# Who empties the key and query banks: ScalarE alone, VectorE adding in SBUF, with the last attention groups overlapped

## The diff under test

ScalarE now reads each bank twice, once for relu(-z) and once for relu(z), and then runs one exponential over the key row and the query row together. VectorE adds the exponentials and the positive parts of both in one addition in SBUF and reads neither bank. TensorE's wait before a bank is written again is for ScalarE's two readings. The key rows have a ring of three, and the key sums follow the projections by two slots where it was three. From group 10 on the stages of an attention group stand in other slots (`LAST`), and the later groups alternate between two buffers for the split queries, so that one group's projection stands in the same slots as the next one's split. The tables for the expert stage are made in slot 68 instead of right after the last unit's slots. The residual rows are loaded and stored by half groups in a ring of three, and the two bias products of an output bank become one. The sends of the first unit's first four tiles count on a semaphore of their own, and the first refill of the ring waits for that one alone.

The core of the diff:

```diff
 SUB = BLOCK // P
 STEP = 4
-LAG = 3
+LAG = 2
 TOP = 8
 UT = 8
 XRING = 6
 QRING = 7
+KRING = 3
+XR = 3
+TAIL = 10
 HI, LO = 0, 1
...
-        def attention(x, first):
-            g, t = (x - NT - first) // TILES, (x - NT - first) % TILES
-            return g if t == 0 and 0 <= g < GROUPS else None
+        WEIGH, SCALE, TURN, SPLIT, PROJECT, ADD = range(6)
+        STEADY = (7, 9, 11, 12, 13, 14)
+        LAST = (6, 9, 10, 11, 15, 16)
+        def attention(x, what, after=0):
+            for g in range(GROUPS):
+                if x == NT + TILES * g + (STEADY if g < TAIL else LAST)[what] + after:
+                    return g
+            return None
...
+        FIRST_SENDS = ORDER_ROWS + CHOICES * (TILES - SUB)
         def sends(w):
-            return ORDER_ROWS + CHOICES * (UT - SUB) if w == 0 else CHOICES * UT
+            return CHOICES * (UT - TILES) if w == 0 else CHOICES * UT
         def sent_through(w):
             return 16 * sum(sends(v) for v in range(w % 3, w + 1, 3))
-        WEIGH, SCALE, TURN, SPLIT, PROJECT, ADD = 7, 9, 11, 12, 13, 14
+        def unit_sent(eng, w):
+            if w == 0:
+                eng.wait_ge(first_sent, 16 * FIRST_SENDS)
+            eng.wait_ge(sent[w % 3], sent_through(w))
...
+        def key_and_query(i):
+            return kqf[:, i % KRING:query_slot(i) + 1:query_slot(i) - i % KRING, :]
+        def query_parts(g):
+            return qs_last if g > TAIL and (g - TAIL) % 2 else qs
...
                     pool.indirect_dma_start(pairs_dram, bass.IndirectOffsetOnAxis(ap=index, axis=0),
-                                            xa[:, (2 * w + t // TILES) % XRING, t % TILES, :], None).then_inc(sent[w % 3], 16)
+                                            xa[:, (2 * w + t // TILES) % XRING, t % TILES, :], None
+                                            ).then_inc(first_sent if w == 0 and t < TILES else sent[w % 3], 16)
...
                 if n >= XRING:
                     w = n // 2 - 3
-                    act.wait_ge(sent[w % 3], sent_through(w))
+                    if n == XRING:
+                        act.wait_ge(first_sent, 16 * FIRST_SENDS)
+                    else:
+                        unit_sent(act, w)
...
-            def key(i):
+            def key_parts(i):
                 act.wait_ge(zk_ready, i + 1)
-                wait(act, kx_used, i - TILES + 1)
-                nc.scalar.activation(kf[:, i % TILES], ps_k[:, 0:C], ACT.Relu, scale=-1.0).then_inc(kneg_ready, 1)
-            def key_exp(i):
-                act.wait_ge(kneg_ready, i + 1)
-                nc.scalar.activation(kf[:, i % TILES], kf[:, i % TILES], ACT.Exp, scale=-1.0).then_inc(kexp_ready, 1)
+                wait(act, kx_used, i - KRING + 1)
+                nc.scalar.activation(key_row(i), ps_k[:, 0:C], ACT.Relu, scale=-1.0).then_inc(kneg_ready, 1)
+                wait(act, kq_ready, i - 1)
+                nc.scalar.activation(positive[:, i % 2, 0], ps_k[:, 0:C], ACT.Relu).then_inc(kpos_ready, 1)
+            def query_parts_of(i):
+                act.wait_ge(z_ready, i + 1)
+                if i % TILES == 0:
+                    wait(act, q_turned, HALVES * (i // TILES - QRING + 1))
+                nc.scalar.activation(query_row(i), ps_q[:, 0:C], ACT.Relu, scale=-1.0).then_inc(negative_ready, 1)
+                nc.scalar.activation(positive[:, i % 2, 1], ps_q[:, 0:C], ACT.Relu).then_inc(positive_ready, 1)
             def copy_logits(i):
                 w = i // UT
                 wait(act, top_at, UT * (w - 1))
                 nc.scalar.copy(logits[:, w % 2, i % UT], ps_k[:, C:KG]).then_inc(logits_copied, 1)
-            def query_relu(i):
-                act.wait_ge(zq_ready, i + 1)
-                if i % TILES == 0:
-                    wait(act, q_turned, HALVES * (i // TILES - QRING + 1))
-                nc.scalar.activation(query_row(i), ps_q[:, 0:C], ACT.Relu, scale=-1.0).then_inc(qneg_ready, 1)
-            def query_exp(i):
-                act.wait_ge(qneg_ready, i + 1)
-                nc.scalar.activation(query_row(i), query_row(i), ACT.Exp, scale=-1.0).then_inc(qexp_ready, 1)
+            def exponential(i):
+                act.wait_ge(kneg_ready, i + 1)
+                act.wait_ge(negative_ready, i + 1)
+                nc.scalar.activation(key_and_query(i), key_and_query(i), ACT.Exp, scale=-1.0).then_inc(exp_ready, 1)
...
             def leading_q(g):
-                wait(act, o_ready, 2 * g)
+                wait(act, o_ready, 2 * (g if g <= TAIL else g - 1))
+                if g > TAIL:
+                    act.wait_ge(z_ready, TT)
                 for h in range(HALVES):
                     act.wait_ge(q_turned, HALVES * g + h + 1)
-                    nc.scalar.copy(qs[:, HI, h], ps_t[:, h, :]).then_inc(q_hi, 1)
+                    nc.scalar.copy(query_parts(g)[:, HI, h], ps_t[:, h, :]).then_inc(q_hi, 1)
...
-                    key(at)
+                    key_parts(at)
                     copy_logits(at)
-                    key_exp(at)
-                    query_relu(at)
+                    query_parts_of(at)
+                    exponential(at)
                     if at % 2 == 1 and at // 2 + 2 < CHUNKS:
                         load_ffn(at // 2 + 2)
-                    query_exp(at)
...
-            def key(i):
-                dve.wait_ge(logits_copied, i + 1)
-                dve.wait_ge(kexp_ready, i + 1)
-                nc.vector.scalar_tensor_tensor(out=kf[:, i % TILES], in0=ps_k[:, 0:C], scalar=1.0, in1=kf[:, i % TILES],
-                                               op0=ALU.add, op1=ALU.max).then_inc(k_ready, 1)
-            def query(i):
-                dve.wait_ge(qexp_ready, i + 1)
-                nc.vector.scalar_tensor_tensor(out=query_row(i), in0=ps_q[:, 0:C], scalar=1.0, in1=query_row(i),
-                                               op0=ALU.add, op1=ALU.max).then_inc(q_ready, 1)
+            def key_query(i):
+                dve.wait_ge(kpos_ready, i + 1)
+                dve.wait_ge(positive_ready, i + 1)
+                dve.wait_ge(exp_ready, i + 1)
+                nc.vector.tensor_tensor(key_and_query(i), key_and_query(i), positive[:, i % 2], ALU.add).then_inc(kq_ready, 1)
...
+                last_unit = w == UNITS - 1
+                if last_unit and u == 0:
                     top_values(w)
                     top_experts(w)
                     choose(w)
-                if s is not None and v == 7:
+                if w is not None and u == (1 if last_unit else 3):
+                    slots(w)
+                if s is not None and v == 2:
+                    copy_sums(s)
+                g = attention(at, SPLIT)
+                if g is not None:
+                    rest_of_q(g)
+                if s is not None and v == 8:
+                    rest_of_m(s)
+                for pair in range(2):
+                    g = attention(at, ADD, pair)
+                    if g is not None:
+                        add_attention(g, pair)
+                if s is not None and v == 6:
                     mask_kv(s)
                 if at < TT:
+                    if t == 2 and n + 1 < GROUPS:
+                        rest_of_xn(n + 1)
+                    key_query(at)
                     if t == 0 and n + 2 < GROUPS:
                         tile_stats(n + 2, range(TILES - 1, TILES))
                     if t == 3 and n + 3 < GROUPS:
                         tile_stats(n + 3, range(TILES - 1))
                     if at % 2 == 1:
                         rest_of_ffn(at // 2)
-                    if t == 2 and n + 1 < GROUPS:
-                        rest_of_xn(n + 1)
-                    key(at)
-                g = attention(at, SPLIT)
-                if g is not None:
-                    rest_of_q(g)
-                if s is not None and v == 9:
-                    rest_of_m(s)
-                if at < TT:
-                    query(at)
-                if w is not None and w < UNITS - 1:
+                if w is not None and not last_unit:
...
+                if at == TT + 4:
+                    tables()
...
-            def keys(i):
-                wait(pe, k_ready, i)
+            def keys_and_queries(i):
+                wait(pe, kneg_ready, i)
+                wait(pe, kpos_ready, i)
                 wait(pe, logits_copied, i)
                 project(i, ps_k[:, 0:KG], slice(0, KG)).then_inc(zk_ready, 1)
-            def queries(i):
-                wait(pe, q_ready, i)
-                project(i, ps_q[:, 0:C], slice(KG, KG + C)).then_inc(zq_ready, 1)
+                wait(pe, negative_ready, i)
+                wait(pe, positive_ready, i)
+                project(i, ps_q[:, 0:C], slice(KG, KG + C)).then_inc(z_ready, 1)
...
             def output_projection(g, pair):
                 pe.wait_ge(q_split, HALVES * (g + 1))
                 pe.wait_ge(m_split, g // GB + 1)
                 pe.wait_ge(bo_moved, 16)
```

(159 more changed lines are left out.)

41 lines of the change are left out of this document (19 added, 22 removed).

## What the kernel has to compute

```python
xn = _layernorm(x)
# linear attention
q = (xn @ Wq.T + bq).reshape(B, T, 16, 16);  k = ...;  v = ...
q = jax.nn.elu(q) + 1.0
k = jax.nn.elu(k) + 1.0
kv = jnp.einsum('bthd,bthe->bhde', k, v)
denom = jnp.einsum('bthd,bhd->bth', q, k.sum(axis=1))
num = jnp.einsum('bthd,bhde->bthe', q, kv)
attn = (num / jnp.clip(denom, 1e-06, None)[..., None]).reshape(B, T, 256) @ Wo.T + bo
# experts, the best 2 of 8 for each token
probs = softmax(xn @ Wg);  topw, topi = top_k(probs, 2)
combine = one_hot(topi, 8) * (topw / topw.sum())   # summed over the two
h = jax.nn.relu(jnp.einsum('nd,edf->enf', xn, W1))
y = jnp.einsum('enf,efd->end', h, W2)
out = x + attn + jnp.einsum('ne,end->nd', combine, y)
```

## Where the time went without the edit

| | before |
|---|---|
| median of 3 runs | 897.41 us |
| the profiled execution, its own time | 898.49 us |
| its span in the profile | 896.7 us |
| TensorE busy (matmul) | 766.1 us, 85% |
| VectorE busy | 436.7 us, 49% |
| ScalarE busy | 365.6 us, 41% |
| GpSimd busy | 419.8 us, 47% |
| mean granted TensorE clock | 0.917 |

### One profiled run, no edit

How to read it: one execution, slowest core, us unless ns; L and a number is a source line. 1 busy time by engine, 2 the same in 40 slices (tenths; PEclk the granted TensorE clock), 3 DMA queues, 4 the chain that set the end, 5 groups by cost and what they waited for, 6 DMA issues and landing times.

```text
span 896.7 us, 18991 instructions
## 1 busy us (share of the span) xinstructions
PE 766.1 (85%) x5580; PEld 714.9 (80%) x5581; DVE 436.7 (49%) x1145; ACT 365.6 (41%) x858; POOL 419.8 (47%) x484
## 2 busy tenths in 40 slices
PE   3878279888888877687599999999999999999992
PEld 2766268777677765566599999999999999999992
DVE  3567187878686877543233333333333333333430
ACT  3766265455645420100144434444443444344340
POOL 4237766473727256100036364555445364554644
PEclk7899698999999986766699999999999999999997
DMA  4436355455545343221789999999999999999973
GB/s 153 130 126 202 125 192 176 157 194 163 199 153 179 122 148 126 90 75 65 229 243 255 254 260 258 245 275 248 258 244 262 259 247 253 248 272 249 261 185 40
DMA packets 82113, 175.32 MB, mean 196 GB/s; under 512 B 10386, under 2 KB 42132, under 8 KB 82068
## 3 DMA queue, kind: packets, MB, share of 16 engines
q1 hardware_dynamic: 47700, 128.16, 44.0%
q0 software_dynamic: 27168, 37.70, 20.9%
q10 hardware_dynamic: 7200, 8.92, 3.6%
HBM read 120.28 MB, written 54.46 MB: 195 GB/s over the span
## 4 chain that ended last, share of the span: by engine, by line
PE 57%; DVE 11%; DMA 10%; ACT 8%; issue 6%; POOL 5%; SPq 1%; POOLq 1%; ACTq 0%; DVEq 0%
PE ps_y L1064 18%; PE ps_h L1064 17%; PE ps_o L1064 7%; DMA out<-ys,token_u 5%; DMA xg<-rows_by_expert 4%; PE ps_q L1064 4%; PE ps_x L1223 3%; POOL rows_by_expert L512 3%; ACT xa L575 3%; PE ps_o L1164 2%; PE ps_g L1105 2%; PE ps_k L1064 2%; DVE qs L878 2%; PE ps_t L1075 1%; ACT kf L592 1%
## 5 line engine op out<-in xcount | busy, mean ns | idle before, releaser
L546 POOL DMA_INDIRECT out<-ys,token_u x142 | 220.8, 1555 | 310.5 <-ACT ys L699 129.1
L1064 PE MATMUL ps_y<-w2s,hts 128*128 x1704 | 221.2, 285 | 0.0
L1064 PE MATMUL ps_h<-xgs,w1b 128*128 128x256 f32 x1704 | 214.4, 282 | 3.0 <-DVE xgs L1035 3.0
L1064 PEld LDWEIGHTS ps_h<-xgs,w1b 128*128 128x128 f32 x1704 | 207.6, 190 | 3.8 <-DVE xgs L1035 3.8
L1064 PEld LDWEIGHTS ps_y<-w2s,hts 128*128 128x128 f32 x1704 | 208.6, 188 | 0.0
L512 POOL DMA_INDIRECT rows_by_expert<-xa,slot_u x124 | 129.8, 1047 | 102.6 <-DVE slot_u L819 67.5
L1040 DVE SCALAR_TENSOR_TENSOR hts<-ps_h,hts 128x512 fp32r<-128x512 f32 x142 | 97.3, 686 | 118.7 <-ACT hts L693 118.5
L1064 PE MATMUL ps_k<-wkq,xns 128*128 128x264 f32 x384 | 69.1, 317 | 54.7 <-DVE kf L743 45.7
L699 ACT ACTIVATE ys<-ps_y,factor 128x256 f32<-128x256 f32 x142 | 59.6, 471 | 131.8 <-PE ps_y L1064 114.9
L1064 PEld LDWEIGHTS ps_k<-wkq,xns 128*128 128x128 f32 x384 | 55.3, 197 | 68.1 <-DVE kf L743 54.1
L693 ACT ACTIVATE hts<-ps_h 128x512 fp32r<-128x512 f32 x142 | 85.5, 602 | 43.7 <-PE ps_h L1064 43.7
(11 more groups left out here) (156 smaller groups left out, 809.3 us busy)
## 6 DMA issues: line engine op xcount, KB each, us to landing
w1b<-w_split SPq DMA_DIRECT2D x142, 512.0 KB, 5.3
xg<-rows_by_expert SPq DMA_DIRECT2D x71, 266.0 KB, 5.0
xt<-in_L_attn_x SPq DMA_DIRECT2D x16, 512.0 KB, 3.8
wraw<-in_L_ffn_W ACTq DMA_DIRECT2D x32, 256.0 KB, 3.3
w_split<-w1p SPq DMA_DIRECT2D x32, 256.0 KB, 3.9
xr<-in_L_attn_x SPq DMA_DIRECT2D x16, 512.0 KB, 4.3
out<-xr SPq DMA_DIRECT2D x16, 512.0 KB, 2.7
out<-ys,token_u POOLq DMA_INDIRECT x142
```

The source lines that it names most:

```text
L546: pool.indirect_dma_start(out_tokens, bass.IndirectOffsetOnAxis(ap=token_u[:, k, s:s + 1], axis=0), ys[:, k, s], None, compute_op=ALU.add) ...
L1064: ins = nc.tensor.matmul(out, stationary(s_), moving(m_), start=first and i == 0, stop=last and i == len(PASSES) - 1)
```

## A guess before measuring

TensorE was taken to pace the tile loop, with gaps; only the loop and attention tail could move, the expert stage staying constant. Gains of 15 + 6 + 23 = 44 us gave about 853 us, range 830 to 878 us.

## On the chip

New time over old: 1.0176, so slower.

The change made the kernel slower: 914.07 us, the median of 4 runs (906.75 to 918.52), against 897.7 us for the kernel before in the same rounds (896.09 to 898.72). The ratio is 1.0176, with a 95% interval of 1.0105 to 1.0247.

The account below looks back on a forecast made before the run.

Parts of the forecast that it names:

- VectorE's bursts hold TensorE, so giving the banks back from ScalarE brings 15 us: Tile loop: with ScalarE's readings releasing both banks, 15 us of some 22 us of key-bank waits would come back.
- about 120 us out of 178: Tile loop: ScalarE's expected busy time after the added readings, up from 99 us and still below TensorE.
- the 37.4 us I had put down to VectorE: Tile loop: TensorE's idle time ahead of the key projection, charged to VectorE's emptying of the key bank.
- ScalarE's added work: Tile loop: two more readings less the saving from joined exponentials, about 0.5 us per tile or 32 us in all.
- The rival that I named: ScalarE's in-order queue sets the pace, adding 32 us; tail gives under 12 us; near 917 us; slower had chance 0.06.
- The first refill: ScalarE's long stall on the first unit's sends: about 6 us back, limited by GpSimd's shift, ready at 99.1 us.
- The tail: Attention groups after the tile loop: overlapped, the 79.2 us stretch approaches TensorE's 58 us, taken as 23 us gained.

## Looking back

### Why the prediction was wrong

The prediction was 853 us, faster than the 897.41 us of the kernel before, and the changed kernel took 914.07 us.

**The main cause.** The change put VectorE's split of the expert weights behind the new addition of key and query. ScalarE's queue issues a weight load after the odd tiles, the load waits for the split, the split stands behind the addition, and the addition waits for ScalarE's exponential of the same tile. So ScalarE stood still for 2 to 3 us at most of the 30 loads, 78.5 us in all where it was 15.7 before, though the work that came next in its queue needed nothing of this. With the split moved back ahead of the addition, and nothing else, the kernel took 876.99 us, 37.1 us less. With the load moved one tile later instead it took 880.17 us. And the kernel before took 21.1 us more (920.69 against 899.58) once a wait of the same kind was built into it. So the cause is shown from both sides. The Trainium skill says on its page "PSUM — Partial Sum Buffer" (section "Engine vs sequencer instructions") that the queues of ScalarE, VectorE and GpSimd are strict FIFO; the trace agrees, with the high part of the input held for 1.97 us behind a load that it does not depend on.

**The step that failed: VectorE's bursts hold TensorE, so giving the banks back from ScalarE brings 15 us.** TensorE's wait for the key bank was indeed released by VectorE before and by ScalarE after. But I priced ScalarE by its busy time alone (about 120 us out of 178, so there seemed to be room), did not read where its queue waits for VectorE, and had no term for the new order of VectorE's steps. TensorE's idle time ahead of the key projections grew from 43.5 to 60.5 us (40 to 350 us). In the early part of the loop, where no attention is mixed in, four tiles took 16.8 us instead of 12.5, with ScalarE busy for only 11.3 us of them: the rest was waiting. With the split moved back they took 13.2 us, with ScalarE busy for 11.4 us. Two rows of the kernel before pointed there, in its waits from 40 to 350 us:

```profile
DVE kf L743 <- ACT kf L592: 48.1, 34, 17.3
...
ACT qf L607 <- DVE w2s L738: 12.6, 9, 3.0
```

By the first, VectorE's work on the key was itself waiting for ScalarE's exponential; that was so ahead of 12 of the 16 waits that make up the 37.4 us I had put down to VectorE. ScalarE already stood in the chain that gives the bank back. By the second, ScalarE's query exponential stood behind a weight load that waited for VectorE's split.

**The new emptying did not bring 15 us even without the wait.** With the split moved back it stood at 876.99 us. The old emptying (ScalarE reads each bank once, VectorE finishes it out of PSUM), in a kernel with all other parts of the change, stood at 869.29 us: a loss of 7.7 us instead of a gain of 15. The two also differ in where VectorE's statistics for later groups stand, so how much of the 7.7 us is the emptying itself is not shown.

**ScalarE's added work was over-sized.** I estimated 32 us more, from two readings of 0.38 us per tile less 0.25 us for joining two exponentials; its busy time rose by 21.1 us (365.6 to 386.7). Readings that follow each other overlap, so that each adds about 0.27 us, and the joined exponential takes 0.65 us where the two took 0.42 us each: about 0.35 us per tile. The rival that I named, ScalarE's work itself becoming the pace and the tail giving little, ended at 917 us, near the measured time, but not by that mechanism: the same readings without the wait take 876.99 us.

**The first refill: right.** ScalarE's first refill of the ring waited for all sends of the first unit; I expected about 6 us from letting it wait for the first ones alone, and no more, because it also needs a value (the shift) that GpSimd makes in the middle of its sends. The gap from the shift to the normalization fell from 5.8 to 0.02 us (the wait before ended at 104.9 us, not at the 105.4 that I read). In the changed kernel the shift itself came 8.7 us later, because the tile loop was late. With the old emptying put back, and a loop that is not late, tiles 16 to 20 took 5.3 us less than before.

**The tail: right in kind, too large.** I took 23 us from overlapping the last attention groups, on the ground that the stretch would approach TensorE's busy time. From ScalarE's first key reading of the last tile to the first expert product it went from 111.84 to 96.78 us, 15.1 us less, and with the old emptying to 103.7 us, 8.1 us less. TensorE is busy for 59.8 us of the 86.1 us up to 436 us, at a granted clock of 0.72, so it does not fill the stretch. It waits for VectorE there as it did before, only for another step: by the waits of the whole span, before for the split of the queries and after for their scaling.

```profile
PE ps_o L1164 <- DVE qs L878: 22.8, 7, 5.8
...
PE ps_t L1194 <- DVE kqf L913: 20.0, 5, 8.8
```

**A sum that came out by luck.** With the old emptying put back all the other parts together made the kernel 30.3 us faster than before, close to the 29 us (6 + 23) that I had forecast for them. But they are made up otherwise: by the trace of that kernel 4.6 us are the earlier start and 11.0 us the tiles 20 to 63, for neither of which I had a term, and the tail gave 8.1 us instead of 23. What brought the 11.0 us was not isolated. Of the 61 us between forecast and measurement, 37 are the wait, 23 the emptying (a loss of 7.7 for a gain of 15), and 2 the difference between the runs of the kernel before; the other parts take off 1.

### What to carry to other kernels

When the release of a buffer is moved to another engine, list every wait in that engine's queue, DMA issues among them, and for each ask whether what it waits for now stands behind something that waits for this engine. Free busy time does not show such a loop; the idle time ahead of an instruction that does not need its releaser does. And when a change bundles several parts, the sum of the good ones can hide behind one line that is out of order: here 30 us of gains stood behind 37 us of waiting.

### What the runs showed that I had not expected

Readings of PSUM that follow each other on ScalarE start closer together than each one lasts. In the kernel after, the two readings of one key bank, at 57 us, last 0.37 and 0.38 us but start 0.26 us apart:

```profile
56.94 0.37 ACT L630 ACTIVATE kqf<-ps_kq 128x256 f32<-128x256 f32 x1
57.20 0.38 ACT L632 ACTIVATE positive<-ps_kq 128x256 f32<-128x256 f32 x1
57.46 0.17 ACT L644 COPY logits<-ps_kq 128x8 f32<-128x8 f32 x1
```

So the price of an added reading is nearer 0.26 us than the 0.38 us of its row. The Trainium skill has this on its page "ScalarE: Activation LUTs" (section "What ACT_TABLE_LOAD costs"): activations back to back overlap by about 93 ns; the rows here show 0.11 us.

The four runs of the changed kernel, 906.75, 912.25, 915.88 and 918.52 us, spread wider than those of any other kernel here, and their mean granted clocks fall as the time rises: 0.914, 0.911, 0.906, 0.898. With a single trace, of the fastest of them, what differs in the slower ones stays open; it does not change the sign of the result.
